# Batch 0's maxima sent in slot 0, heads from step 3, and batch 3's queries moved into slot 2

**Profile.** How to read it: one execution, slowest core, us unless ns; L and a number is a source line. 1 busy time by engine, 2 the same in 40 slices (tenths; PEclk the granted TensorE clock), 3 DMA queues, 4 the chain that set the end, 5 groups by cost and what they waited for, 6 DMA issues and landing times.

```text
span 220.1 us, 4746 instructions
## 1 busy us (share of the span) xinstructions
PE 178.2 (81%) x1773; PEld 135.9 (62%) x1773; DVE 139.6 (63%) x403; ACT 119.2 (54%) x206; POOL 99.2 (45%) x169
## 2 busy tenths in 40 slices
PE   0069749986899867789668889889996999979994
PEld 0046527663567526555455648778795787968893
DVE  4979595706569797787184985758466243755322
ACT  2696765453765966996684442573636635430220
POOL 7651011300687546495835323663447442650451
PEclk9999965699999996999996999999999699999999
DMA  6786999994000310000000000000100000000001
GB/s 197 218 346 147 112 113 112 111 133 142 4 3 1 132 63 0 5 3 2 5 0 0 3 5 3 1 0 4 31 24 0 3 24 6 20 0 27 25 0 48
DMA packets 6490, 11.42 MB, mean 52 GB/s; under 512 B 1700, under 2 KB 5188, under 8 KB 6085
## 3 DMA queue, kind: packets, MB, share of 16 engines
q1 hardware_dynamic: 5317, 10.08, 22.7%
q10 hardware_dynamic: 1088, 1.05, 1.4%
q0 software_dynamic: 64, 0.00, 0.1%
HBM read 6.74 MB, written 1.05 MB: 35 GB/s over the span
## 4 chain that ended last, share of the span: by engine, by line
PE 53%; DVE 20%; ACT 12%; issue 6%; POOL 4%; DMA 3%; SPq 1%; POOLq 0%; DVEq 0%; ACTq 0%
PE PS L1384 7%; PE PS L1316 5%; PE PS L1377 5%; PE PS L1302 4%; PE PS L1217 3%; DVE negm L916 3%; PE PS L1139 3%; PE PS L1080 3%; PE PS L1350 3%; DVE g_h L1008 2%; PE PS L1057 2%; PE PS L1278 2%; ACT swT_s L630 2%; ACT xn L523 2%; PE PS L1281 2%
## 5 line engine op out<-in xcount | busy, mean ns | idle before, releaser
L679 ACT ACTIVATE prob<-PS 128x384 f32<-128x384 f32 x64 | 28.1, 490 | 21.6 <-PE PS L1303 20.8
L916 DVE TENSOR_REDUCE negm<-PS 128x2 f32<-128x512 f32 (+1 forms) x48 | 31.8, 686 | 10.7 <-PE PS L1281 9.9
L506 POOL TENSOR_TENSOR g_l<-cx,g_h 128x256 fp32r<-128x256 f32 x32 | 23.5, 743 | 32.8 <-DVE g_h L1008 32.8
L392 POOL TENSOR_SCALAR_AFFINE_SELECT prob<-prob 128x256 f32<-128x256 f32 x64 | 24.9, 407 | 24.1 <-ACT prob L679 23.9
L694 ACT ACTIVATE cx<-PS 128x256 f32<-128x256 f32 x32 | 12.3, 384 | 37.2 <-PE PS L1377 26.2
L420 POOL TENSOR_TENSOR rstd<-vare,half_neg 128x2 f32<-128x2 f32 x16 | 11.1, 696 | 26.6 <-DVE vare L717 26.6
L1384 PE MATMUL PS<-W_h,g_h 128*128 128x256 f32 x64 | 20.3, 316 | 2.6 <-ACT cx L694 2.3
L1008 DVE CAST g_h<-cx 128x256 fp32r<-128x256 f32 x32 | 11.0, 350 | 14.7 <-ACT cx L694 14.4
L1278 PE MATMUL PS<-caus_b,ident_b 128*128 128x256 bf16 (+1 forms) x48 | 15.1, 314 | 4.9 <-DVE negm L916 3.8
L1384 PE MATMUL PS<-W_l,g_h 128*128 128x256 f32 x64 | 18.2, 284 | 0.0
L1384 PE MATMUL PS<-W_h,g_l 128*128 128x256 f32 x64 | 18.1, 283 | 0.0
(11 more groups left out here) (205 smaller groups left out, 486.3 us busy)
## 6 DMA issues: line engine op xcount, KB each, us to landing
kst<-prob SPq DMA_DIRECT2D x6, 512.0 KB, 17.1
swT_s<-in_swT SPq DMA_DIRECT2D x1, 2048.0 KB, 7.9
x<-in_W1T SPq DMA_DIRECT2D x1, 1024.0 KB, 13.0
x<-in_W2T SPq DMA_DIRECT2D x1, 1024.0 KB, 4.9
out<-x SPq DMA_DIRECT2D x8, 128.0 KB, 1.8
x<-in_x ACTq DMA_DIRECT2D x2, 256.0 KB, 4.4
x<-in_x SPq DMA_DIRECT2D x2, 256.0 KB, 4.0
cx<-in_ctx SPq DMA_DIRECT2D x2, 256.0 KB, 6.2
```

The source lines that it names most:

```text
L392: return nc.gpsimd.affine_select(out=ap, in_=ap, pattern=pattern, base=base, channel_multiplier=mul, compare_op=op, fill=fill)
L506: nc.gpsimd.tensor_tensor(g_l[:, m, :], gT[:, n % 2, :], g_h[:, m, :].bitcast(F32), ALU.subtract).then_inc(g_low, 1)
L679: nc.scalar.activation(prob[:, u % NPROB, :], PS[:, 3 + u % 2, 0:S + P], ACT.Exp, scale=ATT_SCALE).then_inc(exp_done, 1)
L916: nc.vector.tensor_reduce(to, PS[:, n % 2, :].rearrange("p (h k) -> p h k", k=keys), AX.X, ALU.max, negate=True).then_inc(max_done, 1)
```

**Starting point.**

| what | value |
|---|---|
| time, median of 3 runs (lowest to highest) | 221.08 us (218.92 to 221.42) |
| the profiled execution's own time | 221.88 us |
| span of the profiled execution | 220.1 us |
| TensorE matmul, busy | 178.2 us (81%) |
| VectorE, busy | 139.6 us (63%) |
| ScalarE, busy | 119.2 us (54%) |
| GpSimd, busy | 99.2 us (45%) |
| TensorE busy of each 20 us, from 80, 100, 120 and 140 us | 15.65, 15.36, 18.14, 18.25 us |
| VectorE in the same four | 16.87, 10.84, 15.97, 12.61 us |
| ScalarE in the same four | 15.52, 13.32, 7.28, 11.46 us |

**Computes.**

```python
x = x + jnp.tanh(g_xattn[0]) * _L0_xattn_ref(_layernorm(x), ctx_2048, mask)       # fp8 product
x = x + jnp.tanh(g_ffn[0]) * _L0_ffn_ref(_layernorm(x), switch_w, ..., w3, b3)    # 2 of 8 experts
x = x + jnp.tanh(g_xattn[1]) * _L1_xattn_ref(_layernorm(x), ctx_2048, ctx_2048)
x = x + jnp.tanh(g_ffn[1]) * _L1_ffn_ref(_layernorm(x), Wr, br, W1, W2)

# attention, per chunk of 128 keys; q is the layer norm, k = v = ctx
scores = jnp.einsum('bhqd,bhkd->bhqk', q, kj) * SCALE
scores = jnp.where(causal, -jnp.inf, scores)
new_m = jnp.maximum(m, scores.max(axis=-1))
exp_c = jnp.exp(scores - new_m)          # then normalized and multiplied by v

# feed-forward: 256 -> 1024 in 16 blocks -> 256
h = jax.nn.gelu(h, approximate=False) * mask[:, :, None]
y = jnp.einsum('nib,fib->nf', h, W2b)
```

**Modification.**

- Batch 0's maxima are transposed in slot 0 (step 14 of TensorE), into bank 4, without waiting for batch 1's query copies, and VectorE copies them in the step in which it made their parts. Its heads start at step 3 of slot 1 (`FIRST_LAG`).
- VectorE casts the middle parts of batch 2 (ScalarE did) and sets the ones of `vaug` (GpSimd did).
- W2's high part moves on ScalarE from ahead of its slots into slot 2; its low part is made by GpSimd in four parts in slot 2.
- Batch 3's queries: high parts at step 19 of slot 1, the rest, transposes and copies in slot 2.
- Fewer idle turns of TensorE before the first query transposes; `residual_add(2)` goes behind batch 0's statistics; W1's second low part comes later on GpSimd.

```diff
...
 
 ROW_STEPS = (range(12), [*range(12), *range(13, 17)], [*range(3, 11), *range(17, 23)], range(3, 9))
 LAG = 7
+FIRST_LAG = 3
 NPROB = 8
 KS = KQ + 3
 LN_EPS = 1e-5
...
             return slice(32 * n, 32 * (n + 1))
 
         def max_bank(b):
-            return (5, 6, 5, 0)[b]
+            return (4, 6, 5, 0)[b]
 
         def result_bank(t):
 
...
 
 
         TRANSPOSES2, COPIES2 = (4, 5, 10, 12), (5, 6, 11, 13)
+        TRANSPOSES3, COPIES3 = (6, 8, 10, 12), (7, 9, 11, 13)
 
         def row_unit(s, i):
 
...
 
         def output_step(s, i):
 
-            return i - LAG if s == 1 else i
+            return i - FIRST_LAG if s == 1 else i
 
 
         @block.sync
...
             for t in range(TB):
                 pool.wait_ge(qm_done, t + 1)
                 nc.gpsimd.tensor_tensor(first_parts(t)[:, :, 5, :], first_rest(t), first_parts(t)[:, :, 3, :], ALU.subtract).then_inc(qpart_done, 1)
-            W1_rest(1)
             inverse_std(2, 2)
             query_rest(1)
             inverse_std(2, 3)
             query_low(1)
-            pool.wait_ge(xatt_ps, B)
-            nc.gpsimd.memset(vaug[:, :, :, HD:2 * HD].rearrange("p t h d -> p (t h) d"), 1.0).then_inc(vones_done, 1)
+            W1_rest(1)
             query_rest(2)
             query_low(2)
 
-            pool.wait_ge(in_W2, 16)
-            pool.wait_ge(W2_high, 1)
-            nc.gpsimd.tensor_tensor(W2_l[:].rearrange("p m n -> p (m n)"), raw_w,
-                                    W2_h[:].rearrange("p m n -> p (m n)").bitcast(F32), ALU.subtract).then_inc(W2_low, 1)
+            def W2_rest(n):
+                m = slice(2 * n, 2 * (n + 1))
+                pool.wait_ge(in_W2, 16)
+                pool.wait_ge(W2_high, 1)
+                nc.gpsimd.tensor_tensor(W2_l[:, m, :].rearrange("p m n -> p (m n)"), raw_w[:, 2 * D * n:2 * D * (n + 1)],
+                                        W2_h[:, m, :].rearrange("p m n -> p (m n)").bitcast(F32), ALU.subtract).then_inc(W2_low, 1)
 
             for s in range(SLOTS):
                 for i in range(STEPS):
-                    if s == 1 and i == 10:
-                        query_rest(3)
+                    if s == 2 and i in (8, 11, 14, 17):
+                        W2_rest((i - 8) // 3)
+                    if s == 2 and i == 4:
+                        query_low(3)
                     if 1 <= s <= B and 0 <= output_step(s, i) < H:
                         u = H * (s - 1) + output_step(s, i)
 
...
                         diagonal = prob[:, u % NPROB, :].rearrange("p (a q) -> p a q", q=P)[:, 0:3:2, :]
                         where(diagonal, [[0, TB], [1, P]], 0, -1, ALU.is_ge, 0.0).then_inc(prob_done, 1)
                 if s == 1:
-                    query_low(3)
+                    query_rest(3)
                     block_rows()
                     inverse_std(3, 0)
                 if 2 <= s <= B + 1:
...
             query_high(2)
             query_copy(1, 0)
             query_copy(1, 1)
-            query_norm(3)
-            query_middle(2)
             query_copy(1, 2)
             query_copy(1, 3)
-            act.wait_ge(in_W2, 16)
-            act.wait_ge(down_ps, B)
-            nc.scalar.copy(W2_h[:].rearrange("p m n -> p (m n)"), raw_w).then_inc(W2_high, 1)
+            query_norm(3)
 
             for s in range(SLOTS):
                 for i in range(STEPS):
-                    if s == 1 and i == 9:
+                    if s == 1 and i == 19:
                         query_high(3)
+                    if s == 2 and i == 3:
+                        query_middle(3)
+                    if s == 2 and i in COPIES3:
+                        query_copy(3, COPIES3.index(i))
+                    if s == 2 and i == 5:
+                        act.wait_ge(in_W2, 16)
+                        act.wait_ge(down_ps, B)
+                        nc.scalar.copy(W2_h[:].rearrange("p m n -> p (m n)"), raw_w).then_inc(W2_high, 1)
                     if s == 1 and i in COPIES2:
                         query_copy(2, COPIES2.index(i))
                     if 1 <= s <= B and 0 <= output_step(s, i) < H:
...
                         ln_apply(x3, 3, s - 2).then_inc(w_done, 1)
                 if 2 <= s <= B:
                     load_table(ACT.Gelu)
-                if s == 1:
-                    query_middle(3)
-                    for i in range(4):
-                        query_copy(3, i)
                 for m in range(M1):
                     if 2 <= s <= B + 1:
                         n = M1 * (s - 2) + m
...
                 first_residual(b)
             dve.wait_ge(rstd_done[1], B)
             ln_apply(x1, 1, B - 1).then_inc(y_last, 1)
+            dve.wait_ge(xatt_ps, B)
+            nc.vector.memset(vaug[:, :, :, HD:2 * HD].rearrange("p t h d -> p (t h) d"), 1.0).then_inc(vones_done, 1)
 
 
             dve.wait_ge(route_ps, 1)
...
                 for t in range(TB * b, TB * (b + 1)):
                     last = nc.vector.bn_stats(bn[:, t, :], x2[:, t, :])
                 n = mark(last)
-                if b + 2 < B:
-                    residual_add(b + 2)
+                if b == 1:
+                    residual_add(3)
                 dve.wait_ge(dve_step, n)
                 ln_finish(2, TB * b, TB)
+                if b == 0:
+                    residual_add(2)
 
 
             def max_unit(b, i):
...
                         max_unit(*divmod(row_unit(s, i), 12))
                     if row_end(s, i, 1) is not None:
                         max_parts(row_end(s, i, 1))
-                    if s == 0 and i == 9:
+                    if s == 0 and i == 7:
                         query_middle(1)
-                    if s == 1 and i == 2:
+                    if s == 0 and i == 12:
                         max_copy(0)
+                    if s == 0 and i == 13:
+                        query_middle(2)
                     if s >= 1 and row_end(s, i, 4) is not None:
                         max_copy(row_end(s, i, 4))
                     if block_step(s, i) == 5 and blocks:
...
             mix(2)
             mix(3)
             pe.wait_ge(x2_done, 2)
-            idle_turns(6, 6)
+            idle_turns(3, 6)
             query_transposes(0, 0)
             query_transposes(0, 1)
-            idle_turns(2, 6)
             query_transposes(0, 2)
             query_transposes(0, 3)
 
...
 
             def max_transposes(b):
                 pe.wait_ge(negp_done, b + 1)
-                if b < B - 1:
+                if 1 <= b < B - 1:
                     pe.wait_ge(qst_done, 4 * (b + 2))
                 for t in range(TB):
                     last = nc.tensor.transpose(PSB[0:3 * H, max_bank(b), P * t:P * (t + 1)], negp[:, t, :, :].rearrange("p n h -> p (n h)"), ident_b[:])
...
                     pe.wait_ge(W1_low, C)
                     pe.wait_ge(blocks_made, 1)
                 if s == 3:
-                    pe.wait_ge(W2_low, 1)
+                    pe.wait_ge(W2_low, 4)
                 for i in range(STEPS):
                     if row_unit(s, i) is not None:
                         row_scores(*divmod(row_unit(s, i), 12))
-                    if s == 1 and i == 2:
+                    if s == 0 and i == 14:
                         max_transposes(0)
                     if s >= 1 and row_end(s, i, 3) is not None:
                         max_transposes(row_end(s, i, 3))
                     if s == 1 and i in TRANSPOSES2:
                         query_transposes(2, TRANSPOSES2.index(i))
+                    if s == 2 and i in TRANSPOSES3:
+                        query_transposes(3, TRANSPOSES3.index(i))
                     if s == 0 and 12 <= i < 16:
                         query_transposes(1, i - 12)
                     if outs and 0 <= output_step(s, i) < H and output_step(s, i) % 2 == 0:
...
                         hidden(s - 2, m)
                     if outs and m in (2, 4):
                         out_transposes(TB * (s - 1) + m // 2 - 1)
-                    if s == 1 and m < 4:
-                        query_transposes(3, m)
                     if s == SLOTS - 1 and m >= 2:
                         if m == 2:
                             bank7()
```

**After the run.**

| | before | after |
|---|---|---|
| median time (lowest to highest) | 220.79 us (218.92 to 221.42, 4 runs) | 226.43 us (225.87 to 226.86, 4 runs) |
| span of the profiled execution | 220.1 us | 224.7 us |
| TensorE, VectorE, ScalarE, GpSimd busy | 178.2, 139.6, 119.2, 99.2 us | 182.2, 143.7, 118.1, 98.3 us |

The account below looks back on a forecast made before the run. The prediction took TensorE, where the change acts, to be in turn held by waits and nearly full. Its terms, -5.0 - 0.6 + 3.0 = about -2.6 us, gave 218.5 us, range 214.8 to 222.0 us.

Parts of the forecast that it names:

- The maxima sent early let the first head start about 4 us sooner.: Slot 0 into slot 1: batch 0's maxima rows land at about 90 us, so heads start at step 3, about 4 us sooner.
- Fewer idle turns and the earlier statistics give 0.6 us.: Ahead of the first row scores: earlier statistics, an earlier rstd and fewer idle turns give perhaps 0.6 us.
- Slot 1 loses its waits, about 2.5 us, and batch 3's transposes, about 2.4 us, so slot 2 starts about 5 us sooner.: Slot 1: heads beside all row scores remove waits; batch 3's transposes leave its end; slot 2 starts about 5 us sooner.
- The transposes and ScalarE's load in slot 2 give back about 3 us.: Slot 2: returning transposes, W2's cast (1.91 us) and four copies (3.75 us) hold exponentials some 2 us; 3 us given back.
- The strongest way to a slower time: Slot 2: ScalarE's casts and copies hold scores, delaying feature transposes and batch 2's maxima, 4 us more than counted; 222.5 us.

**Why the prediction was wrong.**

The main cause, outright: batch 3's query work and the cast of W2's high part were moved into slot 2, and slot 2 grew from 21.08 to 28.61 us. With both put back it took 21.99 us and the kernel ran at 1.008 of the time before (1.003 to 1.013), against 1.027 (1.020 to 1.034) with both in slot 2; with only the queries there it was 1.018, with only the cast 1.020. The difference of 1.9%, some 4 us, is by the middle of the intervals the larger part of the 5.6 us between the medians.

The forecast was a sum of -5.0 us up to slot 2, -0.6 us ahead of the first row scores and +3.0 us in slot 2. Two of these terms failed. Up to slot 2 the gain was 1.64 us, and slot 2 gave back 7.53 us. Point by point:

- *The maxima sent early let the first head start about 4 us sooner.* Right: 89.71 us instead of 93.98 us, with a wait of 2.46 us for the maxima in slot 0 (2.5 us said), and slot 1's first row scores at 86.47 us instead of 87.17 us.
- *Fewer idle turns and the earlier statistics give 0.6 us.* The first row scores came 0.64 us sooner, but this agreement is no evidence: in eight kernels with the same instructions up to that point they came at 73.26 to 77.33 us, against 73.24 us in the changed kernel.
- *Slot 1 loses its waits, about 2.5 us, and batch 3's transposes, about 2.4 us, so slot 2 starts about 5 us sooner.* Wrong; it started 2.28 us sooner, 0.64 us of it from ahead of the first row scores. The transposes did leave, but the waits didn't: TensorE's idle time from slot 1's first row scores to slot 2 was 4.58 us before and 4.41 us after. It fell from 2.20 to 1.07 us up to the last row scores, which began at 101.71 us instead of 101.76 us with the heads 4 us ahead, and grew from 2.39 to 3.34 us behind them. The waits behind them were 0.64, 0.54 and 0.90 us around the last values and output transposes, and 1.15 us for GpSimd's block rows, which stand behind batch 3's later cast. TensorE's busy time in slot 1 fell by only 1.41 us, at a clock of 0.88 instead of 1.00. In the kernel with the moved work back, heads at step 3 instead of step 7 began 4.48 us sooner and brought slot 2 forward by 0.43 us.
- *The transposes and ScalarE's load in slot 2 give back about 3 us.* The transposes came back as said, but the size was far off, 7.53 us, and so was the way. The waits for exponentials were to grow; they were 1.7 us against 1.8 us before. TensorE's idle time in slot 2 even fell, from 4.10 to 3.67 us; its busy time rose by 7.96 us. Of this about 3.1 us is the moved work, with a little of the clock: with the one wait for the fourth copy shortened, the same instructions took 20.07 us at a clock of 0.86, where the kernel before had 16.98 us at 0.92. The other 4.9 us came with the clock, 0.62 over the slot: half from 107.5 to 121.0 us, after the waits at the end of slot 1, and from 128.0 to 138.0 us, after a wait of 1.40 us for ScalarE's fourth copy. The prediction had no term for TensorE's clock.
- *The strongest way to a slower time* was ScalarE holding the scores, and the feature transposes and maxima coming behind the copies, with 4 us more given back and 222.5 us in all. Its 7 us in slot 2 are close to the 7.53 us measured, but by luck: the waits for exponentials didn't grow, and the 4.9 us of the clock stand in their place. The maxima did come behind the copies (128.53 us instead of 125.61 us), and the feature transposes came 9.89 us after slot 2's start instead of 7.86 us, at half clock. Its time was too small for the most part because it kept the 5 us up to slot 2.

The clock and ScalarE's load can't be told apart as two separate costs. With 16 idle turns in the gaps at the end of slot 1 the clock stayed at 0.99 up to slot 2 and was 0.87 in it, and the busy time fell to 20.07 us, but TensorE's idle time in slot 2 rose to 6.78 us, the waits for exponentials to 2.7 us; slot 2 took 26.85 us and the ratio was 1.024. With only the wait for the fourth copy shortened, the second half-clock stretch was gone from the trace, slot 2 took 24.40 us and the ratio was 1.013 (1.002 to 1.024). With both edits the clock fell later in slot 2, behind other waits, and the ratio was 1.038 (1.026 to 1.049). All three intervals meet that of the changed kernel (1.020 to 1.034), so on the time no edit to the waits alone is shown to help or to hurt. With the shorter wait and the cast of W2's high part moved to the end of slot 1, slot 2 took 25.33 us and the clock fell in it again. What is shown is the sum: the work moved there costs. The traces agree with a slot 2 in which TensorE waits on ScalarE at full clock and is slow at half clock.

What stays open: why the rest of the change, which brings the first head forward by about 4 us, measured 1.008 and not under 1. In its trace the way from the first row scores to slot 2 took 38.08 us, as before (38.10 us); with only the query work back and the cast still in slot 2 it took 36.99 us. Heads back at step 7 gave 1.001 (0.995 to 1.008), whose interval meets the other. The small moves (VectorE's casts and memset, the order on GpSimd, W2's low part in four) were not tried one by one.

The Trainium skill, page "TensorE: Matmul & The Clock Gate", section "What's actually happening", names two levels, 1.2 and 2.4 GHz, and nothing between; the trace agrees, with 0.50 in both stretches of slot 2 and 1.00 in every half microsecond from 121.0 to 127.5 us between them.

**What to carry to other kernels.**

Work moved into a busy stage can be paid twice when TensorE's clock falls there: once as work, once as the speed of all the other work. Here slot 2's busy time rose by 7.96 us, of which about 3.1 us was the moved work. Before heads are started earlier, add up TensorE's idle time over the whole slot and not only before the first head: here 1.1 us was saved up to the last row scores and 1.0 us came back behind them. And look at what the next stage waits for before a gap is filled with idle turns: in the one kernel where that was tried alone, TensorE kept its clock and then waited 3.1 us longer in slot 2.

**What the hardware showed that was not expected.**

- The clock fell in different places in kernels that differ by one wait. With the shorter wait alone TensorE had waits of 0.28 and 0.96 us for exponentials at 126.82 and 128.11 us and kept its full clock to the hidden layer; with W2's cast moved as well it had 0.29 and 0.96 us at 125.79 and 127.08 us and fell to half at 127 us. The same matmul behind the second wait, in the first kernel and in the second:

```profile
128.11 0.27 PE L1311 MATMUL PS<-swT_s,kst 99*128 99x256 bf16 x1 [0.96 <-ACT prob L687]
127.08 0.37 PE L1311 MATMUL PS<-swT_s,kst 99*128 99x256 bf16 x1 [0.96 <-ACT prob L687]
```

- Where the clock was at half, a matmul of 512 columns took 0.63 us against 0.38 us, and 24.94 us of slot 2's busy time stand where the same 198 instructions took 20.07 us at 0.86 or 0.87.
- VectorE's cast of 32 columns for the maxima's parts took 1.27 us at 124.48 us, while GpSimd made a part of W2's low half (1.27 us from 124.45 us); at 98.39 us, with GpSimd idle, the same cast had taken 0.18 us. The Trainium skill, page "SBUF — State Buffer", section "SBUF: two separate sides", says that GpSimd and some VectorE instructions (those in a two-port mode, and some with two inputs in SBUF) share one pair of ports, and that whichever starts first holds it for the whole instruction while the other is blocked. These rows of the changed kernel agree with it: GpSimd started 0.03 us ahead of the cast and ended 0.03 us ahead of it.

```profile
98.39 0.18 DVE L930 CAST negp<-negm 128x32 bf16<-128x32 f32 x1
...
124.45 1.27 POOL L484 TENSOR_TENSOR W_l<-x,W_h 128x512 fp32r<-128x512 f32 x1
124.48 1.27 DVE L930 CAST negp<-negm 128x32 bf16<-128x32 f32 x1
```
